# A tile's block products in two halves, two column groups at a time, with the order of all engines laid out anew

## The chip, the cores and the metric

The kernel runs on the 8 cores of one Trainium2 chip as one program, with no traffic between the cores. The time is the device time of the slowest core in microseconds (us). The engines are named PE (TensorE, matmuls; its weight loads are listed apart as PEld), DVE (VectorE), ACT (ScalarE), POOL (GpSimd) and SP (SyncE, which issues the transfers).

## The reference, cut to what matters

A block of a network in macaron form: half a feed-forward step, a state-space mixer, and half a feed-forward step again, each on a layer norm of the running `x` of shape (2, 2048, 256).

```python
x = x + 0.5 * ffn(layernorm(x))        # sigmoid(x w1) * (x w2), then w3; weights rounded to -1, 0, 1
x = x + mixer(layernorm(x))
x = x + 0.5 * ffn(layernorm(x))
# mixer: z, xBC, dt = split(h @ W_in * mup); xBC = silu(causal conv of 4 taps); dt = softplus(dt + bias)
# 64 heads of 8 channels, a state of 128 per channel:
state = state * exp(-dt * exp(A_log)) + (dt * x_t) outer B_t
y_t   = state . C_t + D * x_t
# out = (y * silu(z)) scaled by its root mean square, times norm_w, @ W_out
```

## The kernel before, in words

Each core computes 512 of the 4096 tokens and, for the state that reaches them, works through up to three units of 512 tokens ahead of its own ("light" units, u = 0 to 2; its own is u = 3). First come the feed-forward passes 0 to 3 (`up`, `sig`, `hid`, `hhi`, `hlo`, `down`, `res`) and, overlapping with them, the projections of the mixer (`c`, `dt`, `z`), the convolutions on DVE (`conv`), and the light units' state (`X`, `B`, `ds`, `state`). Then come `decays` 0 to 19: PE sums logarithms through masks into two banks by turns, and ACT takes the exponential (line 1092) into `dec` and `L`.

Then the core's own 512 tokens go through four tiles of 128 tokens, t = 0 to 3. A tile is cut into 4 blocks of 32 tokens (`NB` = 4, `BLK` = 32), and its output is the sum of four things: `skipx` (line 1196, D times x), `yst` (line 1149, what the state brings), `yoff` (line 1159, earlier blocks of the tile) and `diag` (line 1182, inside a block). For `diag`, DVE's `m` (line 1290) multiplies L by the masked products Gd of B and C into one tile M of 128 x 2048, and ACT's `xb` (line 1237) spreads dt times x into XB by 16 copies. For every one of 16 heads of a quarter and every block c there is then one product with 32 columns of M as weights; block c writes the partitions 32 c to 32 c + 31 of the bank YIN, through the array's column group c, and the loop runs over the heads outside and the four blocks inside. A tile's `y` adds YIN and the sum of the others, `gate` multiplies by silu(z), `turn` (line 1206) transposes it, `out` (line 1219) projects it, and `fin` adds it to x. `bg` (lines 1128 to 1133) makes the products of B and C, `g` (lines 1279, 1281) masks them, `xt` (line 1116) and `xdt` bring x into tokens and times dt, `tds`, `sd` and `s` carry the state on to the next tile, `t1`, `t2` and `sum` scale yst and yoff and add them.

M, XB, Gd and YIN are there once, so `m` of a tile waits for the tile before's `diag` (`yin_r`), `xb` too, `g` waits for `m` (`m_r`), and `y` waits for `diag`.

After the tiles, the last feed-forward runs in two passes of 256 tokens (`up.4`, `up.5`, `down.4`, `down.5`), beginning with the transposes `T.4.0` and `T.4.1` (line 701) as soon as tiles 0 and 1 are done.

The order of work on PE, DVE, ACT and POOL is written out by hand in a table, `ORDER`, one list for each engine; each step waits for semaphores that its function names. The banks in which the projections and transposes land are assigned by a small program that goes through PE's list.

Of the kernel before, what the change touches and what calls it, by code (L numbers as in the profile page):

```python
# [82 lines left out]
def parsed(text):  # L83
# [5 lines left out]
        wsum.0 wsum.1 keep.0 T.0.0 T.0.1 keep.1 keep.2 wsum.2 up.0.0 up.0.1 up.0.2 T.1.0 up.0.3 T.1.1 up.0.4  # L89
        up.0.5 down.0.0 down.0.1 up.1.0 down.0.2 wnorm.0.0 up.1.1 down.0.3 down.0.4 up.1.2 down.0.5 T.2.0 T.2.1  # L90
        up.1.3 up.1.4 down.1.0 down.1.1 up.1.5 down.1.2 up.2.0 T.3.0 up.2.1 t.0.0 up.2.2 t.0.1 down.1.3 T.3.1
        down.1.4 down.1.5 dt.0.0 c.0.0 up.2.3 c.0.1 up.2.4 down.2.0 c.0.2 down.2.1 up.2.5 down.2.2 c.0.3 up.3.0
        c.0.4 down.2.3 up.3.1 down.2.4 up.3.2 down.2.5 t.1.0 up.3.3 t.1.1 seg.0.0 up.3.4 dt.1.0 X.0.0 X.0.1
# [1548 lines left out]
```

## Time and profile before

| what | us |
|---|---|
| median of the runs (233.1 to 234.0) | 233.36 |
| the profiled execution | 233.31 |
| its span on the slowest core | 231.8 |
| PE busy, share of the span | 196.0, 85% |
| ACT busy | 177.9, 77% |
| DVE busy | 176.9, 76% |
| POOL busy | 142.7, 62% |

The span runs from the first to the last instruction of the slowest core, here core 7; some 1.5 us of the time lie outside of it. The cores' spans lie between 229.9 and 231.8 us, and TensorE's granted clock was full on all of them (0.996 or more of 2.4 GHz). Busy time of PE counts matmuls as in flight, whose ends are modelled.

### The profile page before, as it was taken

Reading aid. Unit: us, or ns where it says so; the run is one execution under the profiler, and the core shown is the slowest. Engines: PE = TensorE matmul, PEld = TensorE weight load, DVE = VectorE, ACT = ScalarE, POOL = GpSimd, SP = SyncE. Lnnn points to the kernel's source line nnn. Section 1 sums busy time; section 2 is a strip of 40 time slices with the busy share of each in tenths; the row PEclk is TensorE's granted clock in tenths of the full one; section 3 lists DMA queues with packets and bytes.
Section 4 is the critical chain, followed back from the end, with each engine's and each line's share of the span. In section 5 each row is a group of like instructions: output and inputs, shape, how many; then the busy total and the mean of one; then the engine's idle time right before and its main releaser. Section 6 shows DMA issues by size and latency. Waiting matters only on the chain.

```text
span 231.8 us, 6105 instructions; the slowest of 8 cores (229.9 to 231.8 us)
## 1 busy us (share of the span) xinstructions
PE 196.0 (85%) x1889; PEld 124.8 (54%) x1889; DVE 176.9 (76%) x417; ACT 177.9 (77%) x356; POOL 142.7 (62%) x167
## 2 busy tenths in 40 slices
PE   0039889999999989889679778789998989799994
PEld 0037346665746545555356333466656747577772
DVE  0188887976599999699988999999675766956432
ACT  0464789999889958889977989989897791857760
POOL 6030799895598878999789400320559968643551
PEclk9999999999999999999999999999999999999999
DMA  5999540000000000000000000000000000000002
GB/s 115 255 272 274 154 62 6 0 3 0 0 3 3 0 0 3 1 3 3 0 1 3 0 0 3 3 0 3 0 0 7 4 3 3 0 3 3 3 4 91
DMA packets 9456, 7.47 MB, mean 32 GB/s; under 512 B 4752, under 2 KB 8528, under 8 KB 9424
## 3 DMA queue, kind: packets, MB, share of 16 engines
q1 hardware_dynamic: 9424, 7.07, 12.2%
q8 instruction: 16, 0.26, 0.5%
q14 instruction: 16, 0.13, 0.2%
HBM read 6.55 MB, written 0.52 MB: 31 GB/s over the span
## 4 chain that ended last, share of the span: by engine, by line
PE 60%; issue 11%; DVE 10%; POOL 6%; ACT 6%; DMA 5%; SPq 0%; DVEq 0%; ACTq 0%; POOLq 0%
PE bank L537 17%; PE bank L571 9%; DMA dec<-w2T_in 5%; PE bank L724 3%; PE bank L1182 3%; PE bank L1081 3%; PE bank L701 3%; PE bank L1219 2%; PE bank L715 2%; POOL shared L675 2%; PE bank L1159 2%; DVE xc_light L1006 2%; PE bank L1149 2%; PE bank L580 2%; PE bank L1196 2%
## 5 line engine op out<-in xcount | busy, mean ns | idle before, releaser
L537 PE MATMUL bank<-shared,w12T 128*128 128x512 f16 x176 | 41.4, 379 | 1.5 <-DVE shared L660 1.4
L1006 DVE SCALAR_TENSOR_TENSOR xc_light<-bank,cw,xc_light 128x509 f32<-128x509 f32 (+2 forms) x45 | 33.5, 745 | 0.5 <-issue 0.2
L675 POOL TENSOR_TENSOR shared<-shared 128x512 f16<-128x512 f32 (+1 forms) x24 | 28.6, 1195 | 4.4 <-ACT shared L669 4.3
L724 PE MATMUL bank<-xnT,wi 128*128 128x512 f16 x126 | 29.8, 379 | 1.7 <-DVE seam L979 1.6
L537 PEld LDWEIGHTS bank<-shared,w12T 128*128 128x128 f16 x176 | 16.8, 98 | 19.3 <-issue 2.4
L571 PE MATMUL bank<-w3T,shared 128*128 128x256 f16 (+1 forms) x192 | 24.0, 272 | 0.2 <-POOL shared L675 0.2
L660 DVE SCALAR_TENSOR_TENSOR shared<-bank,shared 128x512 f32<-128x512 f32 (+1 forms) x24 | 16.4, 684 | 7.9 <-ACT shared L651 5.6
L571 PEld LDWEIGHTS bank<-w3T,shared 128*128 128x128 f16 (+1 forms) x192 | 18.4, 97 | 6.4 <-issue 1.5
L1237 ACT ACTIVATE XB<-xdt 32x128 f32<-32x128 f32 x64 | 19.6, 307 | 2.3 <-PE bank L1182 1.6
L724 PEld LDWEIGHTS bank<-xnT,wi 128*128 128x128 f16 x126 | 11.9, 98 | 14.4 <-issue 3.1
L487 POOL TENSOR_TENSOR rstdF<-vepsF,mhalf 128x4 f32<-128x4 f32 (+2 forms) x7 | 6.2, 886 | 20.3 <-DVE vepsF L478 20.3
L651 ACT ACTIVATE shared<-bank 128x512 f32<-128x512 f32 (+1 forms) x24 | 14.2, 591 | 5.7 <-PE bank L537 5.5
L669 ACT ACTIVATE shared<-shared 128x512 f16<-128x512 f32 (+1 forms) x24 | 14.6, 622 | 2.8 <-DVE shared L660 2.8
L1355 POOL TENSOR_TENSOR xu<-xdt,dec 128x512 f32<-128x512 f32 x12 | 16.7, 1420 | 0.0
L461 DVE BATCH_NORM_STATS2 statsF<-x 128x6 f32<-128x256 f32 x20 | 7.2, 411 | 10.9 <-DMA x<-x_in 10.6
L805 ACT ACTIVATE xc_light<-bank,cb,cw 128x509 f32<-128x509 f32 x15 | 11.5, 767 | 4.0 <-PE bank L724 2.9
L587 PE MATMUL bank<-wsum,ones 128*128 128x1 f32 x6 | 1.4, 302 | 14.5 <-ACT zs L1527 14.5
L907 POOL TENSOR_TENSOR xc_light<-xc_light,g 128x512 f32<-128x512 f32 x10 | 12.7, 1271 | 0.8 <-ACT g L901 0.6
L1006 DVE SCALAR_TENSOR_TENSOR xc<-bank,cw,xc 128x509 f32<-128x509 f32 (+2 forms) x18 | 12.6, 739 | 0.2
L942 POOL TENSOR_TENSOR dt_e<-dts,expA 128x256 f32<-128x256 f32 x3 | 2.2, 733 | 16.1 <-DVE dts L936 16.0
L1290 DVE TENSOR_TENSOR M<-shared,Gd 128x2048 f32<-128x2048 f32 x4 | 10.3, 2580 | 2.2 <-ACT shared L1092 1.5
L537 PE MATMUL bank<-xnT,w12T 128*128 128x256 f16 x88 | 11.3, 272 | 0.6 <-DVE xnT L636 0.5
(203 smaller groups left out, 516.2 us busy)
## 6 DMA issues: line engine op xcount, KB each, us to landing
x<-x_in SPq DMA_DIRECT2D x4, 512.0 KB, 13.1
xc<-W_in_in SPq DMA_DIRECT2D x1, 1344.0 KB, 15.4
M<-w1T_in SPq DMA_DIRECT2D x1, 704.0 KB, 6.3
dec<-w2T_in SPq DMA_DIRECT2D x1, 704.0 KB, 11.3
xu<-w3T_in SPq DMA_DIRECT2D x1, 640.0 KB, 11.2
wo<-W_out_in SPq DMA_DIRECT2D x1, 512.0 KB, 5.5
out<-x SPq DMA_DIRECT2D x2, 256.0 KB, 2.2
zs<-mup_in SPq DMA_DIRECT2D x1, 256.0 KB, 12.6
```

The source lines that it names most:

```text
L537: ins = nc.tensor.matmul(dst[0:n, :], w12T[:, k, col:col + n], xsplit[f][j][:, k, 0:pass_tokens(f)], start=(k == 0 and j == 0), stop=(k == ...
L571: ins = nc.tensor.matmul(dst, hsplit[f // SPLIT][j][0:n, m, at:at + P], w3T[0:n, m, :], start=(m == 0 and j == 0 and t % 2 == 0), stop=(m ...
L651: nc.scalar.activation(dst, src, ACT.Sigmoid, scale=1.0 / XS).then_inc(sig_ready, 1)
L660: nc.vector.scalar_tensor_tensor(out=dst, in0=src, scalar=HS, in1=factor, op0=ALU.mult, op1=ALU.mult).then_inc(hid_ready, 1)
L669: nc.scalar.activation(high, src, ACT.Copy).then_inc(hhi_ready, 1)
L675: nc.gpsimd.tensor_tensor(low, src, high, ALU.subtract).then_inc(hlo_ready, 1)
L724: ins = nc.tensor.matmul(dst[:], wi16[jw][:, k, col:col + P], xnT[:, jx, k, :], start=(i == 0), stop=(i == len(PRODUCTS) - 1))
L805: nc.scalar.activation(dst[:, TAPS - 1:], src[:, TAPS - 1:], ACT.Identity, scale=cw[:, n, TAPS - 1:TAPS], bias=cb[:, n:n + 1]).then_inc(ci ...
L907: nc.gpsimd.tensor_tensor(dst, dst, csig[at % 2], ALU.mult).then_inc(silu_l, 1)
L1006: ins = nc.vector.scalar_tensor_tensor(out=dst[:, shift:], in0=src[:, 0:UNIT - shift], scalar=cw[:, n, tap:tap + 1], in1=dst[:, shift:], o ...
L1237: ins = nc.scalar.activation(XB[q * BLK:(q + 1) * BLK, c, :, q * HP:(q + 1) * HP], xdt[t % 2][c * BLK:(c + 1) * BLK, q * P:(q + 1) * P].re ...
L1355: ins = nc.gpsimd.tensor_tensor(by_head(xu[:, i, :]), src, heads_bc(dec[:, U_1 + i, t, :]), ALU.mult)
```

## The change

`m` and `diag` get a part, 0 or 1. Part 0 covers the blocks 0 and 1, part 1 the blocks 2 and 3. `m.t.part` makes 128 x 1024 of M, and waits only for the same part of the tile before's product; `diag.t.part` runs over the 16 heads outside and its two blocks inside. The number of products and what each reads and writes stay. The semaphores `m_r` and `yin_r` count two for a tile, so XB, Gd and `y` wait for both parts.

All four lists of `ORDER` are laid out anew, from the first pass on; the steps in them are the same but for the halves. Of the part around the tiles, PE's and DVE's list and the end of ACT's read as shown.

```diff
-        def pe_tile_diag(pe, t):
+        def pe_tile_diag(pe, t, part):
-            pe.wait_ge(m_r, t + 1)
+            pe.wait_ge(m_r, 2 * t + part + 1)
             pe.wait_ge(xb_r, t + 1)
             for h in range(HQ):
-                for c in range(NB):
+                for c in range(part * NB // 2, (part + 1) * NB // 2):
...
@@ act_tile_xb @@
-                act.wait_ge(yin_r, t)
+                act.wait_ge(yin_r, 2 * t)
...
@@ dve_tile_g @@
-                dve.wait_ge(m_r, t)
+                dve.wait_ge(m_r, 2 * t)
...
-        def dve_tile_m(dve, t):
+        def dve_tile_m(dve, t, part):
+            half = NB // 2
+            c0, cols = part * half, slice(part * half * HQ, (part + 1) * half * HQ)
...
-                dve.wait_ge(yin_r, t)
+                dve.wait_ge(yin_r, 2 * (t - 1) + part + 1)
...
-            nc.vector.tensor_tensor(M[:].rearrange("p i (c h) -> p i c h", c=NB),
-                                    L[:, :, t, :].rearrange("p i (c h) -> p i c h", c=NB),
+            nc.vector.tensor_tensor(M[:, :, cols].rearrange("p i (c h) -> p i c h", c=half),
+                                    L[:, :, t, cols].rearrange("p i (c h) -> p i c h", c=half),
...
@@ dve_tile_y @@
-            dve.wait_ge(yin_r, t + 1)
+            dve.wait_ge(yin_r, 2 * t + 2)
```

```diff
@@ tensor @@
-        decays.15 X.2.0 z.3.0 X.2.1 X.2.2 c.3.5 ct.2.0 decays.16 X.2.3 B.2.0 z.3.1 xt.0 decays.17 ds.2.0 bg.0
-        decays.18 decays.19 skipx.0 tds.0 xt.1 yst.0 yoff.0 z.3.2 xt.2 bg.1 diag.0 yst.1 yoff.1 tds.1 turn.0
-        skipx.1 z.3.3 bg.2 diag.1 yoff.2 yst.2 out.0 skipx.2 bg.3 xt.3 diag.2 turn.1 tds.2 out.1 yst.3 skipx.3
-        turn.2 yoff.3 diag.3 T.4.0 out.2 T.4.1 turn.3 up.4.0 up.4.1 out.3 up.4.2 tt.0 up.4.3 up.4.4 down.4.0
+        seg.2.0 decays.16 ct.2.0 decays.17 z.3.0 X.2.0 B.2.0 c.3.5 X.2.1 X.2.2 X.2.3 z.3.1 decays.18 xt.0 ds.2.0
+        decays.19 bg.0 skipx.0 yst.0 xt.1 yoff.0 tds.0 xt.2 z.3.2 bg.1 diag.0.0 diag.0.1 yst.1 yoff.1 xt.3 z.3.3
+        skipx.1 tds.1 bg.2 turn.0 diag.1.0 diag.1.1 out.0 yst.2 yoff.2 skipx.2 tds.2 bg.3 diag.2.0 turn.1
+        diag.2.1 out.1 yst.3 turn.2 yoff.3 skipx.3 diag.3.0 T.4.0 diag.3.1 T.4.1 out.2 turn.3 up.4.0 up.4.1
@@ vector @@
-        xwl.2.1 xwl.2.0 ct.2.0 xwl.2.2 conv.3.5.0 xwl.2.3 conv.3.5.1 conv.3.5.2 conv.3.5.3 xdt.0 state.2 g.0 m.0
-        xdt.1 t2.0 t1.0 g.1 s.0 xdt.2 y.0 gate.0 m.1 t2.1 t1.1 g.2 ms.0 s.1 y.1 gate.1 t2.2 m.2 t1.2 g.3 xdt.3
-        fin.0 ms.1 m.3 y.2 s.2 gate.2 fin.1 stats.F.4 aggr.F.4 var.F.4 t1.3 t2.3 y.3 xlo.4.0 gate.3 ms.2 xlo.4.1
+        state.2 g.0 m.0.0 xdt.1 m.0.1 t2.0 s.0 t1.0 g.1 xdt.2 m.1.0 y.0 gate.0 t2.1 t1.1 m.1.1 xdt.3 g.2 ms.0
+        s.1 y.1 m.2.0 gate.1 t1.2 fin.0 t2.2 m.2.1 s.2 g.3 ms.1 m.3.0 y.2 gate.2 fin.1 stats.F.4 aggr.F.4
+        var.F.4 t1.3 t2.3 m.3.1 xlo.4.0 y.3 ms.2 gate.3 xlo.4.1 fin.2 stats.F.5 aggr.F.5 ms.3 var.F.5 hid.4.0
@@ scalar @@
-        decays.10 decays.11 decays.12 decays.13 seg.2.0 decays.14 decays.15 csig.2.4 z.3.0 csig.3.0 csig.3.1
-        c.3.5 csig.3.2 csig.3.3 B.2.0 z.3.1 csig.3.4 csig.3.5 decays.16 decays.17 w3last decays.18 btok.0
-        decays.19 xb.0 z.3.2 btok.1 xb.1 sqr.0 btok.2 z.3.3 gt.0 xb.2 sqr.1 gt.1 btok.3 xb.3 gt.2 apply.F.4
+        decays.12 decays.13 c.3.4 decays.14 decays.15 seg.2.0 decays.16 csig.2.4 csig.3.0 z.3.0 csig.3.1
+        csig.3.2 B.2.0 c.3.5 csig.3.3 csig.3.4 decays.17 z.3.1 csig.3.5 decays.18 decays.19 btok.0 xb.0 z.3.2
+        btok.1 xb.1 sqr.0 z.3.3 btok.2 gt.0 xb.2 sqr.1 gt.1 btok.3 xb.3 apply.F.4 sqr.2 xhi.4.0 gt.2 xhi.4.1
```

## Rows read from the trace of the kernel before

**Rows 1.** Table of stretches: microseconds from the start, length, each engine's busy time (instructions).

```profile
105.00:150.00 45.00, 36.30 (x241) 20.25 (x238) 42.72 (x119) 40.19 (x78) 24.15 (x25) 1.00 0.01 1
...
160.00:174.68 14.68, 14.68 (x148) 8.78 (x147) 9.81 (x16) 13.16 (x31) 7.28 (x8) 1.00 0.01 2
174.68:209.15 34.47, 31.11 (x731) 21.92 (x718) 24.81 (x42) 23.00 (x68) 25.08 (x21) 1.00 0.01 3
```

**Rows 2.** Timeline of PE around the tiles: start, length, what, count, idle before.

```profile
170.34 1.06 PE L1149 MATMUL bank<-S,xc 128*32 128x512 f32 x8
...
172.19 1.47 PE L715 MATMUL bank<-wi,xnT 128*128 128x512 f16 x6
...
174.68 1.47 PE L1182 MATMUL bank<-XB,M 128*32 128x32 f32 x87
176.79 0.79 PE L1182 MATMUL bank<-XB,M 128*32 128x32 f32 x40 [0.63 <-issue]
...
177.40 1.08 PE L1149 MATMUL bank<-S,xc 128*32 128x512 f32 x7
...
183.61 2.07 PE L1182 MATMUL bank<-XB,M 128*32 128x32 f32 x128
185.58 1.06 PE L1159 MATMUL bank<-xu,Goff 128*32 128x512 f32 x6
187.43 0.62 PE L1159 MATMUL bank<-xu,Goff 128*32 128x512 f32 x1 [0.79 <-issue]
...
189.26 1.99 PE L1219 MATMUL bank<-wo,gT 128*128 128x256 f32 x8
...
193.38 2.06 PE L1182 MATMUL bank<-XB,M 128*32 128x32 f32 x128
195.37 0.66 PE L1206 MATMUL bank<-identf,g 128*128 128x128 f32 x4
...
196.92 1.97 PE L1219 MATMUL bank<-wo,gT 128*128 128x256 f32 x8
200.15 1.06 PE L1149 MATMUL bank<-S,xc 128*32 128x512 f32 x8 [1.26 <-DVE S L1324]
...
203.55 2.01 PE L1182 MATMUL bank<-XB,M 128*32 128x32 f32 x128
205.49 0.44 PE L701 MATMUL bank<-identf,xn_ffn 128*128 128x128 f32 x2
...
209.15 1.91 PE L537 MATMUL bank<-xnT,w12T 128*128 128x256 f16 x16 [0.47 <-DVE xnT L636]
```

**Rows 3.** The diagonal's records in diag.3: shortest, median and longest duration in ns.

```profile
L1182 PE MATMUL bank<-XB,M x128: 193/221/227, 203.6 to 205.3; 128*32 128x32 f32 x128
```

**Rows 4.** Stretches at diag.3's start, PE on line 1182 only: (x records in flight).

```profile
203.57:203.60 0.03, 0.03 (x8) 1.00 0.00 0
203.60:203.63 0.03, 0.03 (x8) 1.00 0.00 0
203.63:203.66 0.03, 0.03 (x12) 1.00 0.00 0
203.66:203.69 0.03, 0.03 (x12) 1.00 0.00 0
```

**Rows 5.** The line of M on DVE: shortest, median and longest duration in ns.

```profile
L1290 DVE TENSOR_TENSOR M<-shared,Gd x4: 2283/2436/3167, 169.2 to 195.6; 128x2048 f32<-128x2048 f32 x4
```

**Rows 6.** Timeline of ACT ahead of the first tile's product.

```profile
164.26 0.63 ACT L897 ACTIVATE xc<-xc 128x512 f32<-128x512 f32 x1 [0.87 <-DVE xc L1006]
164.91 1.28 ACT L1092 ACT_TABLE_LOAD   x1
166.20 1.08 ACT L1092 ACTIVATE shared<-bank 128x512 f32<-128x512 f32 x2
167.17 0.41 ACT L1536 ACTIVATE w3last<-w3T 64x256 f32<-64x256 f16 x1
...
168.88 5.08 ACT L1237 ACTIVATE XB<-xdt 32x128 f32<-32x128 f32 x16
```

More of the change, by code:

```diff
@@ L88 @@
     "tensor": parsed("""
[L89 to L93, printed above, removed]
@@ L99 @@
-        decays.18 decays.19 skipx.0 tds.0 xt.1 yst.0 yoff.0 z.3.2 xt.2 bg.1 diag.0 yst.1 yoff.1 tds.1 turn.0
-        skipx.1 z.3.3 bg.2 diag.1 yoff.2 yst.2 out.0 skipx.2 bg.3 xt.3 diag.2 turn.1 tds.2 out.1 yst.3 skipx.3
-        turn.2 yoff.3 diag.3 T.4.0 out.2 T.4.1 turn.3 up.4.0 up.4.1 out.3 up.4.2 tt.0 up.4.3 up.4.4 down.4.0
-        tt.1 down.4.1 up.4.5 down.4.2 up.5.0 up.5.1 down.4.3 up.5.2 down.4.4 up.5.3 up.5.4 down.4.5 down.5.0
-        up.5.5 down.5.1 down.5.2 down.5.3 down.5.4 down.5.5
+        wsum.0 wsum.1 keep.0 T.0.0 T.0.1 keep.1 keep.2 wsum.2 up.0.0 up.0.1 up.0.2 up.0.3 T.1.0 T.1.1 down.0.0
@@ new lines @@
+        up.0.4 down.0.1 up.0.5 down.0.2 up.1.0 down.0.3 wnorm.0.0 up.1.1 down.0.4 down.0.5 T.2.0 T.2.1 up.1.2
+        up.1.3 down.1.0 up.1.4 down.1.1 up.1.5 T.3.0 down.1.2 T.3.1 up.2.0 down.1.3 up.2.1 t.0.0 down.1.4 t.0.1
+        up.2.2 down.1.5 dt.0.0 c.0.0 c.0.1 up.2.3 up.2.4 c.0.2 down.2.0 up.2.5 down.2.1 up.3.0 c.0.3 up.3.1
+        c.0.4 down.2.2 down.2.3 up.3.2 up.3.3 t.1.0 down.2.4 t.1.1 seg.0.0 down.2.5 X.0.0 up.3.4 dt.1.0 X.0.1
+        X.0.2 up.3.5 X.0.3 c.1.0 c.1.1 down.3.0 down.3.1 down.3.2 c.1.2 down.3.3 down.3.4 down.3.5 c.1.3 t.2.0
@@ L104 @@
+        skipx.1 tds.1 bg.2 turn.0 diag.1.0 diag.1.1 out.0 yst.2 yoff.2 skipx.2 tds.2 bg.3 diag.2.0 turn.1
+        diag.2.1 out.1 yst.3 turn.2 yoff.3 skipx.3 diag.3.0 T.4.0 diag.3.1 T.4.1 out.2 turn.3 up.4.0 up.4.1
+        out.3 up.4.2 up.4.3 tt.0 down.4.0 up.4.4 up.4.5 tt.1 down.4.1 down.4.2 down.4.3 up.5.0 up.5.1 down.4.4
+        up.5.2 down.4.5 up.5.3 up.5.4 down.5.0 up.5.5 down.5.1 down.5.2 down.5.3 down.5.4 down.5.5
     """),
@@ new lines @@
+        xhi.1.0 hhi.0.2 xhi.1.1 hhi.0.3 sig.0.4 wisq sig.0.5 hhi.0.4 sig.1.0 hhi.0.5 apply.F.2 hhi.1.0 sig.1.1
+        wihi xhi.2.0 sig.1.2 hhi.1.1 xhi.2.1 hhi.1.2 sig.1.3 apply.F.3 hhi.1.3 sig.1.4 sig.1.5 xhi.3.0 hhi.1.4
+        apply.M.0 hhi.1.5 sig.2.0 xhi.3.1 t.0.0 t.0.1 sig.2.1 sig.2.2 hhi.2.0 expA dt.0.0 c.0.0 hhi.2.1 c.0.1
+        dts.0.2 dts.0.3 hhi.2.2 sig.2.3 dts.0.4 sig.2.4 c.0.2 hhi.2.3 w3last dts.0.5 csig.0.0 dts.0.6 sig.2.5
+        dts.0.7 csig.0.1 sig.3.0 hhi.2.4 hhi.2.5 c.0.3 sig.3.1 csig.0.2 c.0.4 hhi.3.0 apply.M.1 hhi.3.1 csig.0.3
@@ new lines @@
+        sig.3.2 t.1.0 sig.3.3 t.1.1 seg.0.0 hhi.3.2 dt.1.0 hhi.3.3 csig.0.4 sig.3.4 sig.3.5 c.1.0 c.1.1 dts.1.2
+        dts.1.3 hhi.3.4 dts.1.4 hhi.3.5 dts.1.5 c.1.2 csig.1.0 apply.M.2 csig.1.1 dts.1.6 dts.1.7 c.1.3 B.0.0
+        c.1.4 csig.1.2 t.2.0 t.2.1 apply.M.3 csig.1.3 t.3.0 dt.2.0 csig.1.4 t.3.1 seg.1.0 dt.3.0 dmat c.2.0
+        dts.3.2 dts.2.2 dts.3.3 c.2.1 dts.3.4 dts.3.5 B.1.0 dts.3.6 c.2.2 dts.3.7 dts.2.3 dts.2.4 dts.2.5
+        csig.2.0 csig.2.1 c.2.3 c.2.4 dts.2.6 c.3.0 csig.2.2 c.3.1 dts.2.7 stack.0 csig.2.3 decays.0 decays.1
@@ L154 @@
-        silu.0.0 silu.0.1 hlo.2.4 pow.M.1 make.5 dts.0.14 hlo.2.5 silu.0.2 hlo.3.0 dts.0.17 silu.0.3 xnlo.1.0
-        xnlo.1.1 hlo.3.1 bmask.0 hlo.3.2 dts.1.0 hlo.3.3 dts.1.1 hlo.3.4 bmask.1 hlo.3.5 silu.0.4 silu.1.0
-        pow.M.2 silu.1.1 pow.M.3 silu.1.2 dts.1.14 xnlo.2.0 xnlo.2.1 dts.1.17 silu.1.3 bmask.2 bmask.3 dts.2.0
-        silu.1.4 dts.2.1 dts.2.14 decay.1 dts.2.17 decay.2 xw.0 xu.0 sd.0 xu.1 sum.0 xw.1 sd.1 xu.2 sum.1 xw.2
-        sd.2 rs.0 sum.2 rs.1 xu.3 pow.F.4 sum.3 rs.2 pow.F.5 rs.3 hlo.4.0 pow.F.6 hlo.4.1 hlo.4.2 hlo.4.3
+        make.0 make.1 make.2 pow.F.0 pow.F.1 wimup hlo.0.0 hlo.0.1 make.3 xlo.1.0 hlo.0.2 xlo.1.1 hlo.0.3
@@ new lines @@
+        pow.F.2 hlo.0.4 hlo.0.5 wiscale clear hlo.1.0 pow.F.3 xlo.2.0 hlo.1.1 xlo.2.1 hlo.1.2 pow.M.0 hlo.1.3
+        hlo.1.4 hlo.1.5 xnlo.0.0 xnlo.0.1 hlo.2.0 xlo.3.0 dts.0.0 dts.0.1 make.4 hlo.2.1 make.5 hlo.2.2 xlo.3.1
+        hlo.2.3 silu.0.0 hlo.2.4 pow.M.1 hlo.2.5 dts.0.14 silu.0.1 hlo.3.0 silu.0.2 dts.0.17 silu.0.3 hlo.3.1
+        xnlo.1.0 xnlo.1.1 bmask.0 hlo.3.2 hlo.3.3 dts.1.0 dts.1.1 bmask.1 hlo.3.4 hlo.3.5 pow.M.2 silu.0.4
+        silu.1.0 silu.1.1 pow.M.3 dts.1.14 xnlo.2.0 silu.1.2 xnlo.2.1 dts.1.17 silu.1.3 dts.2.0 silu.1.4 dts.2.1
@@ L159 @@
+        bmask.2 decay.1 bmask.3 dts.2.14 dts.2.17 decay.2 xw.0 xu.0 sd.0 xu.1 sum.0 xw.1 sd.1 xu.2 sum.1 xw.2
+        rs.0 sd.2 sum.2 rs.1 xu.3 pow.F.4 sum.3 rs.2 pow.F.5 rs.3 hlo.4.0 hlo.4.1 pow.F.6 hlo.4.2 hlo.4.3
         hlo.4.4 hlo.4.5 hlo.5.0 hlo.5.1 hlo.5.2 hlo.5.3 hlo.5.4
```

73 lines of the change are left out of this document (30 added, 43 removed).

## The prediction

> **What bounds the kernel now.** I read the page's busy times first: PE leads, then ACT and DVE, close together, an average over unlike stages. So next the table of stretches [rows 1]. From 105 to 150 us DVE is busy 42.72 of 45 us and PE only 36.30: the convolutions on DVE bound that part. From 160 us to the first diagonal product at 174.68 PE is busy for all 14.68 us. From there to the first up projection of the last passes at 209.15 PE works 31.1 of 34.47 us. So where the diff touches the tiles, PE's list of work is the clock, and an edit is worth what it adds to that list plus or minus what it does to the 3.3 us of holes.
>
> PE's timeline names the holes [rows 2]: 0.63 us inside diag.0 and 0.79 us inside yoff.2, both put down to "issue" (nothing that the profile shows was awaited), 1.26 us ahead of yst.3 (DVE's S), 0.47 us ahead of up.4.0; the small rest lies just before that. One stretch is swollen besides: yoff.2 with yst.2 takes 189.26 - 185.58 = 3.68 us, 0.79 of it the hole, where yst.0 with yoff.0 took 172.19 - 170.34 = 1.85. That is about 1.0 us more that goes with the hole.
>
> **What one diagonal product costs.** A tile's product is 128 matmul records (64 products in f32, two records each) and as many weight loads. diag.1 to diag.3 keep PE 2.07, 2.06 and 2.01 us [rows 2]; less the last record's own 0.22 us [rows 3] that is 1.79 to 1.85 us from the first start to the last, 14.1 to 14.6 ns for each of 127 steps, and 57 ns for a round over the four column groups. The next work starts 0.13 us after the last record. The question of the case is what sets the 57 ns: each group by itself, or something that all four share. The start of diag.3, cut into stretches of about 28 ns, tells. No record takes less than 193 ns [rows 3], so in these stretches none ends, each row of [rows 4] counts the records in flight, and a rise is a start: 8, 8, 12, 12. Four start, then for a whole stretch none, then four again. A server shared by all, at 14.3 ns each, would let two start in every stretch. Instead four go out within one stretch, at 7 ns each or less, and then every group seems shut for the rest of its 57 ns.
>
> **The change, part by part.**
>
> *Products in halves, two groups at a time.* The number of products, weight loads and records stays 128 a tile. With blocks 0 and 1 first and 2 and 3 after, a round holds two records instead of four. If a group is shut for 57 ns, 64 rounds take 3.65 us instead of 32 in 1.83: +1.83 us a tile, +7.3 us in four. Bounds: 0, if the 57 ns were a shared cost of four records at 14.3 ns each, so that a round of two took 28.6 ns; +7.3 if they belong to each group. I take +7.3, by the bursts of [rows 4].
>
> The halves are also separated by turn.1 (tile 2) and T.4.0 (tile 3), work of the whole array, so the array's mode changes four times more. From diag.2 into turn.1 PE's next start comes 1.99 us after diag.2's first, from diag.1 into yoff.2, which keeps the column mode, 1.97 [rows 2]. So a change of mode costs 0.02 us here, 0.1 in four, which I leave out. The Trainium skill's TensorEngine Tiling (Array Packing), Key Properties, says that changing the tiling mode, not just the tile, drains TensorE; with a drain as long as one record's 0.22 us [rows 3] the sum would be 0.9 us more instead of 0.1.
>
> *M in halves.* M costs 2.28 to 3.17 us for 2048 columns [rows 5], so a half costs 1.14 to 1.58. What an instruction costs apart from its columns the trace does not show for M: at least nothing, at most that half an M costs as much as the shortest whole one, +1.1 us a half. I take +0.1 us a tile, near the lower end, since the times differ by 0.9 us at one size, so columns and company set them. DVE works 24.81 of 34.47 us in that stretch [rows 1]; its 9.7 us of idle time hide the 0.4 us, and at the upper end of 1.1 x 8 = 8.8 us they would be all but gone and each M half could come late. The gain is that m(t+1).0 waits only for diag(t).0; in tile 1 DVE's list puts it ahead of y, so it runs under the second half. In tile 2 y.1 stands ahead of m.2.0 and waits for diag.1.1, so m.2.0, gate.1, t1.2, fin.0, t2.2 and m.2.1 queue behind it, and PE's skipx.2, bg.3 and diag.2 wait for some of them; but out.0, yst.2 and yoff.2 give PE about 3.6 us of work meanwhile.
>
> *XB.* ACT copies XB(t) in 5.08 us [rows 6], and may begin only when both halves of diag(t-1) are done, so with a hand-off of about 0.15 us at either end (an estimate, by the 0.13 us above) 5.4 us pass from one product to the next. PE's own work in between, from [rows 2]: after diag.0 it was 183.61 - 177.40 = 6.2 us, and xt.3 (about 0.5) joins it: 6.7. After diag.1 it was 193.38 - 185.58 = 7.8, less the hole and the swelling 6.0; xt.3 leaves and tds.2 (about 1.0) joins: 6.5. After diag.2 it was 203.55 - 195.37 = 8.2, less the hole 6.9; turn.1 and tds.2 (196.92 - 195.37 = 1.55) leave: 5.4. XB is hidden behind the first two and just even with the third; without that cover it would add what is missing, no more.
>
> *The order of the tiles.* xt.3 stands earlier, T.4.0 fills a place inside diag.3, and yst.3 no longer waits behind the 3.17 us M, as s.2 stands ahead of m.3.0 and y.2 on DVE. I let the 1.26 us hole and the 0.47 us one go. The two "issue" holes come in or after long runs of short instructions; at half the pace there is time to hide them, and the swollen 1.0 us with them. Walking PE's list from 174.7 with a product of 3.7 us (3.65 and the last record's way, less what overlaps): diag.0 to 178.4, 6.7 to 185.1; diag.1 to 188.8, 6.5 to 195.3; diag.2 with turn.1 to 199.5, 5.4 to 204.9; diag.3 with T.4.0 to 209.0; then T.4.1, out.2 and turn.3 (209.15 - 205.49 less holes and T.4.0, 2.7): up.4.0 at 211.7, +2.5. The other way round, by sums, 31.1 - 1.0 + 7.3 = 37.4 against 34.47 is +2.9, and 0.3 for hand-offs at XB.3 makes +3.2. I take +3.0. If nothing is recovered it is +7.3. From up.4.0 on the list is the same work in nearly the same order, and I count nothing.
>
> *ACT's order ahead of the tiles.* The exps of the decays and the silus of csig and z need different tables, and each change shows as a load of 1.28 us [rows 6]. Before, decays.16 to 19 follow the last csig in one run. After, decays.17 stands alone between csig.3.4 and z.3.1, and csig.3.5 is followed by decays.18: two loads more, +2.57 us on ACT, while w3last (0.41 us) leaves and decays.16 (some 0.5) moves ahead of the silus. XB.0 ended at 168.88 + 5.08 = 173.96 and diag.0 started at 174.68, so 0.7 us of the rest is covered; csig.3.5 also comes up to 2 us later, and PE's bg.0 and yst.0 wait for it, with everything behind them. PE has ds.2.0 and decays.19 to do meanwhile, so I count +0.5 us. Bounds: 0, covered wholly; +2.2 (2.57 - 0.41), on the path wholly. In the trace a load follows the silu at once (164.26 + 0.63 to 164.91) and the exp follows the load at once [rows 6]. The Trainium skill's ScalarE: Activation LUTs, What ACT_TABLE_LOAD costs, adds a drain and puts a switch at 2.66 us; by that two more would be 5.3 us on ACT rather than 2.57, and the sum up to 2.7 us higher. The trace disagrees here.
>
> *The rest of the order* is shuffled from the first pass on, with the same steps. On DVE, which bounds 105 to 150 us, nothing is added. I count 0, with 1.5 us either way: PE has 8.7 us of holes there [rows 1] that a better order might use, and DVE 2.3 us that a worse one might add to.
>
> **Sum.** The profiled execution took 233.31 us (span 231.8), the median of the runs is 233.36. 233.3 + 3.0 + 0.5 = **236.8 us**; without what the order recovers, 233.3 + 7.3 + 2.2 = 242.8.
>
> **The rivals.**
> (1) *The pace is shared.* If a round of two groups takes half of a round of four, the product costs what it did, and M's early half and the new order are pure gain: 3.3 less the two "issue" holes, 1.9 us, less 0.5 for the tables: 233.3 - 1.9 + 0.5 = 231.9; with the "issue" holes gone too, 230.5. It decides from a round of two under about 35 ns. For it: 57 ns is also just four times 14.3. Against: the bursts of four with silence between them.
> (2) *The dearer product is paid for by the order.* +7.3 stays, but all holes, the swollen stretch, and 2 us ahead of the tiles are recovered: 233.3 + 7.3 - 3.3 - 1.0 - 2 = 234.3, no change. For it: every engine's list is new, and PE's holes at 105 to 150 us are large. Against: DVE is full there and loses no work.
> (3) *ACT becomes the bound of the tiles.* XB, now begun after a longer product, with the tables: each tile is then 5.1 + 3.7 + 0.3 plus the ACT steps between, about 0.6, that is 9.7 us, about what PE's list needs with the product (6.7, 6.5 or 5.4 and 3.7: 10.4, 10.2, 9.1). It would decide in the third tile alone and add 0.6 us, or 1.7 if the tables are on the path as well: 238.5 at most. For it: XB has no cover in the third tile. Against: there is cover in the others.
>
> **Chances and range.** That a group has its own 57 ns I give 0.82, (1) 0.18. Of the 0.82, 0.70 ends slower ((3) included), from 234.6 to 239.4, and 0.12 is (2). Of (1) 0.15 is faster and 0.03 lands near no change. About 0.5% (1.2 us) is what a measurement of this kernel can tell from no change. So faster 0.15, same 0.15, slower 0.70. The range 232.0 to 239.4 takes in (2) and (3) and leaves out most of (1) and the far ends, less than 2 in 10.
>
> **What would show it.** Each diag half with 64 records should take 1.8 to 1.9 us, and records should start in pairs every 57 ns; at about 0.95 us a half, (1) holds and the prediction is wrong by its main term. The "issue" holes inside diag.0 and yoff.2 should be gone. ACT should show two table loads more ahead of XB.0, which should end near 175. up.4.0 should start near 212.5 and the last work on PE end some 3.5 us later than now. If diag.0 itself starts earlier or later than 174.7 by over 1 us, the reshuffle ahead of the tiles has done what I counted as nothing.

## The result, and the profile after

The changed kernel takes 238.67 us (median of four runs, 237.75 to 239.14) against 233.55 us of the kernel before on the same chips (233.1 to 234.0): a ratio of 1.0214 [1.0177, 1.0252]. The profiled execution took 238.62 us, with a span of 237.1 us on its slowest core and 236.7 on core 7, the core whose rows were read before. So it is slower by 5.1 us, where the forecast was 3.5 us and 236.8. All times and ratios, here and in the tables, leave out executions in which cores of a die ran at a lower granted clock.

Where the time went can be told on core 7 by three marks on PE: the first up projection, the first diagonal product, and the first up projection of the last passes.

| core 7, us | before | after | difference | forecast |
|---|---|---|---|---|
| first up projection starts | 21.39 | 21.44 | +0.05 | 0 |
| from there to diag.0 | 153.29 | 155.08 | **+1.8** | +0.5 |
| diag.0 to up.4.0 | 34.47 | 37.45 | **+3.0** | +3.0 |
| up.4.0 to the end of PE's last work | 19.27 | 19.43 | +0.2 | 0 |

The tiles came out as forecast. The part ahead of them did not.

**The tiles.** PE's timeline of the changed kernel, to be held against [rows 2] (start, length, what, count, idle before):

```profile
176.52 3.52 PE L1183 MATMUL bank<-XB,M 128*32 128x32 f32 x122
...
186.80 3.67 PE L1183 MATMUL bank<-XB,M 128*32 128x32 f32 x128
190.41 1.99 PE L1220 MATMUL bank<-wo,gT 128*128 128x256 f32 x8
...
196.79 2.02 PE L1183 MATMUL bank<-XB,M 128*32 128x32 f32 x64
198.74 0.66 PE L1207 MATMUL bank<-identf,g 128*128 128x128 f32 x4
199.33 2.02 PE L1183 MATMUL bank<-XB,M 128*32 128x32 f32 x64
...
206.86 2.04 PE L1183 MATMUL bank<-XB,M 128*32 128x32 f32 x64
208.83 0.44 PE L702 MATMUL bank<-identf,xn_ffn 128*128 128x128 f32 x2
209.20 2.02 PE L1183 MATMUL bank<-XB,M 128*32 128x32 f32 x64
...
213.50 0.63 PE L1207 MATMUL bank<-identf,g 128*128 128x128 f32 x4 [0.19 <-issue]
213.97 1.91 PE L538 MATMUL bank<-xnT,w12T 128*128 128x256 f16 x16
```

A whole product now keeps PE 3.67 us instead of 2.06, a half 2.02 to 2.04. The holes of [rows 2] are gone; between diag.0 and up.4.0 PE has one left, of 0.19 us. The table of the start of diag.3's second half shows the pace (from, to, length, PE busy, x records in flight), as [rows 4] did:

```profile
209.24:209.27 0.03, 0.03 (x2) 1.00 0.00 0
209.27:209.30 0.03, 0.03 (x4) 1.00 0.00 0
209.30:209.33 0.03, 0.03 (x4) 1.00 0.00 0
209.33:209.36 0.03, 0.03 (x6) 1.00 0.00 0
```

The count rises by two in every second stretch of 28 ns, where before it rose by four. The silence between two bursts has stayed; only half as many records go out in a burst. A half measures 1.80 us from its first start to its last (median over the cores), that is 28.6 ns for each of 63 steps, and 57 ns for a round of two. M's line costs the same in halves as it did whole [rows 5]:

```profile
L1294 DVE TENSOR_TENSOR M<-shared,Gd x8: 1214/1219/1730, 170.5 to 206.7; 128x1024 f32<-128x1024 f32 x8
```

**Ahead of the tiles.** ACT's timeline has the two added table loads, as foreseen:

```profile
163.44 1.28 ACT L1093 ACT_TABLE_LOAD   x1
164.74 0.60 ACT L1093 ACTIVATE shared<-bank 128x512 f32<-128x512 f32 x1
165.35 1.28 ACT L810 ACT_TABLE_LOAD   x1
166.65 0.69 ACT L810 ACTIVATE zs<-bank,wi_scale 128x512 f32<-128x512 f32 x1
167.23 0.62 ACT L898 ACTIVATE xc<-xc 128x512 f32<-128x512 f32 x1
167.87 1.28 ACT L1093 ACT_TABLE_LOAD   x1
...
170.37 5.10 ACT L1238 ACTIVATE XB<-xdt 32x128 f32<-32x128 f32 x16
```

XB.0 ends at 175.47, 1.5 us later than [rows 6] had it. But PE works without a hole from 159.39 to diag.0 at 176.52, so nothing waited for ACT there: the loads cost nothing. The Trainium skill's ScalarE: Activation LUTs, What ACT_TABLE_LOAD costs, gives a switch 2.66 us with its drain; the rows show 1.28 us and the next instruction right behind, and the measurement decides.

The time was lost much earlier. This is the table of stretches of the kernel before, for the part ahead of [rows 1]'s last two stretches (length, then busy time and instructions of PE, its weight loads, DVE, ACT, POOL):

```profile
21.40:60.00 38.60, 36.95 (x222) 21.72 (x223) 31.07 (x75) 33.52 (x59) 30.32 (x30) 1.00 0.21 47
60.00:105.00 45.00, 42.03 (x307) 25.25 (x305) 39.83 (x98) 37.92 (x66) 38.80 (x44) 1.00 0.01 2
```

And of the kernel after:

```profile
21.40:60.00 38.60, 37.33 (x231) 22.66 (x232) 29.11 (x75) 33.78 (x60) 31.91 (x30) 1.00 0.16 35
60.00:105.00 45.00, 40.35 (x288) 23.64 (x287) 40.17 (x97) 36.88 (x64) 39.20 (x44) 1.00 0.01 2
105.00:150.00 45.00, 37.26 (x248) 20.88 (x246) 42.31 (x116) 40.85 (x78) 23.45 (x24) 1.00 0.01 2
```

DVE, which bounds the later stretches of this part, idles 38.60 - 29.11 = 9.5 us by 60 us, where before it was 38.60 - 31.07 = 7.5. From 60 to 150 it idles 90 - 82.48 = 7.5 us, before 90 - 82.55 = 7.5 [rows 1]. So on core 7 DVE idles 2.0 us more by 60 us and does not make it up by 150. PE did no less by then (37.33 against 36.95); what differs is which steps came first.

The other cores bear out the first half of this and not all of the second. Counted from each core's own first up projection, DVE idles 9.4 to 9.6 us in the first 38.6 us on all eight cores, and before it was 7.4 to 7.5. But on cores 1, 2 and 6 it idles 2.1 us less than before in the 45 us behind that, so that after 128.6 us only 0.2 to 0.3 us are left, and diag.0 still comes 1.4 to 1.5 us late (1.6 to 1.8 on the others). There four small multiplications of `wo` took 2.9 us together, against 1.13 on core 1 before, and a step that is held counts as busy. Idle time alone is therefore not the whole account.

Two places in that stretch show steps that wait or are held. The timeline of the kernel after, DVE, ACT and POOL together:

```profile
34.34 2.44 ACT L827 ACTIVATE wi<-xc 128x2688 f16<-128x2688 f32 x1
...
36.89 0.60 ACT L652 ACTIVATE shared<-bank 64x512 f32<-64x512 f32 x1
...
37.66 0.68 DVE L661 SCALAR_TENSOR_TENSOR shared<-bank,shared 64x512 f32<-64x512 f32 x1 [2.36 <-ACT shared L652]
...
40.53 3.99 DVE L479 TENSOR_SCALAR vepsF<-mvF 128x4 f32<-128x4 f32 x1
40.55 0.54 POOL L845 TENSOR_TENSOR wi_scale<-wi_norm,mhalf 128x1 f32<-128x1 f32 x1
...
42.72 1.80 DVE L683 SCALAR_TENSOR_TENSOR x<-bank,x 128x512 f32<-128x512 f32 x2
43.34 1.16 POOL L676 TENSOR_TENSOR shared<-shared 128x512 f16<-128x512 f32 x1
```

The same places in the kernel before:

```profile
34.20 0.59 ACT L651 ACTIVATE shared<-bank 64x512 f32<-64x512 f32 x1 [0.27 <-PE bank L537]
...
34.69 2.43 ACT L826 ACTIVATE wi<-xc 128x2688 f16<-128x2688 f32 x1
...
35.95 0.68 DVE L660 SCALAR_TENSOR_TENSOR shared<-bank,shared 64x512 f32<-64x512 f32 x1 [1.15 <-POOL shared L675]
...
38.85 1.17 POOL L675 TENSOR_TENSOR shared<-shared 128x512 f16<-128x512 f32 x1
38.91 1.13 DVE L478 TENSOR_SCALAR vepsF<-mvF 128x4 f32<-128x4 f32 x1
...
40.12 0.69 DVE L660 SCALAR_TENSOR_TENSOR shared<-bank,shared 128x512 f32<-128x512 f32 x1
```

First, ACT's long pass over wi (2.44 us) stood behind the sigmoid of a half-height tile and now stands ahead of it; DVE's step on that tile waits 2.36 us for ACT, where before it waited 1.15 us for POOL. Second, a tiny addition on DVE (vepsF, 128x4) spans 3.99 us and DVE's next step begins 2.19 us after it; before, 1.13 us and 1.21. The time for which vepsF is held counts as busy, so it comes on top of the idle 2.0 us. These are readings; neither place was changed by itself.

### The profile page after: what moved, and what is told of

Read it like the earlier page. It is cut to its first block, busy times and chain, and to the rows that moved or that the text cites. A ratio compares the mean times of both kernels' runs of the same rounds, so it can differ in the third digit from the quotient of the medians.

```text
span 237.1 us, 6128 instructions; the slowest of 8 cores (234.3 to 237.1 us)
## 1 busy us (share of the span) xinstructions
PE 203.3 (86%) x1889; PEld 131.3 (55%) x1889; DVE 178.6 (75%) x421; ACT 180.4 (76%) x358; POOL 142.6 (60%) x167
## 4 chain that ended last, share of the span: by engine, by line
PE 55%; DVE 16%; issue 14%; DMA 5%; ACT 5%; POOL 3%; DVEq 1%; SPq 0%; POOLq 0%; ACTq 0%
PE bank L538 14%; PE bank L572 7%; PE bank L1183 6%; DMA dec<-w2T_in 5%; PE bank L725 4%; DVE xc_light L1007 3%; PE bank L702 2%; PE bank L1220 2%; DVE xc L1007 2%; DVE seam L980 2%; PE bank L581 2%; PE bank L1197 2%; PE bank L1150 2%; PE bank L716 2%; PE bank L765 2%
## 5 line engine op out<-in xcount | busy, mean ns | idle before, releaser
L676 POOL TENSOR_TENSOR shared<-shared 128x512 f16<-128x512 f32 (+1 forms) x24 | 29.9, 1253 | 4.8 <-ACT shared L670 4.4
L1359 POOL TENSOR_TENSOR xu<-xdt,dec 128x512 f32<-128x512 f32 x12 | 15.2, 1297 | 0.5 <-PE bank L1160 0.5
L1183 PE MATMUL bank<-XB,M 128*32 128x32 f32 x512 | 15.5, 222 | 0.0
L1183 PEld LDWEIGHTS bank<-XB,M 128*32 128x32 f32 x512 | 14.9, 151 | 0.6 <-issue 0.5
```

Of the source, the lines that this page charges most:

```text
L676: nc.gpsimd.tensor_tensor(low, src, high, ALU.subtract).then_inc(hlo_ready, 1)
L1183: ins = nc.tensor.matmul(dst, M[:, :, c * HQ + h], XB[:, c, h, :], start=False, stop=True, tile_position=(0, c * BLK), skip_group_check=True)
L1359: ins = nc.gpsimd.tensor_tensor(by_head(xu[:, i, :]), src, heads_bc(dec[:, U_1 + i, t, :]), ALU.mult)
```

## The experiments

Twelve kernels ran. Each is told by the median over the eight cores of the same three parts, and by the pace of the product (diag.1 from its first start to its last; "half" is one of two).

| kernel | time us | ratio to before | ahead | tiles | tail | product us |
|---|---|---|---|---|---|---|
| before | 233.55 | 1 | 153.28 | 34.32 | 19.27 | 1.85 |
| after | 238.67 | 1.0214 [1.0177, 1.0252] | 155.01 | 37.30 | 19.43 | 3.46, half 1.80 |
| e1_heads | 234.51 | 1.0063 [1.0029, 1.0098] | 154.90 | 33.33 | 19.41 | half 0.91 |
| e2_pairs | 237.30 | 1.0148 [1.0101, 1.0194] | 153.22 | 37.63 | 19.29 | 3.45 |
| e3_splice | 237.07 | 1.0148 [1.0099, 1.0198] | 153.49 | 37.30 | 19.42 | as after |
| e4_splice_heads | 233.33 | 0.9999 [0.9962, 1.0037] | 153.72 | 33.22 | 19.42 | as e1 |
| e5_single | 248.91 | one run | 153.28 | 49.95 | 19.28 | 6.63 |
| e6_turned | 237.38 | 1.0151 [1.0112, 1.0190] | 153.81 | 36.90 | 19.28 | 1.09 |
| e7_tables | 239.67 | 1.0261 [1.0204, 1.0318] | 156.37 | 37.31 | 19.42 | as after |
| e8_all | 235.04 | 1.0067 [1.0034, 1.0101] | 153.98 | 34.11 | 19.43 | half 0.56 |
| e9_turned_L | 235.97 | 1.0113 [1.0084, 1.0143] | 157.25 | 32.85 | 19.27 | 1.09 |
| e10_all_L | 237.43 | 1.0177 [1.0141, 1.0213] | 157.38 | 32.92 | 19.43 | half 0.56 |
| e11_pairs_turned_L | 240.21 | 1.0297 [1.0256, 1.0338] | 159.19 | 34.15 | 19.42 | half 1.01 |
| e12_turned_write | 237.46 | 1.0151 [1.0119, 1.0183] | 153.57 | 36.83 | 19.27 | 1.09 |

Each ratio is to the runs of the kernel before on the same chip.

**e1_heads: halves by heads, four groups a round.** The kernel after, its halves cut the other way: eight heads of all four blocks instead of sixteen heads of two.

```
-            for h in range(HQ):
-                for c in range(part * NB // 2, (part + 1) * NB // 2):
+            for h in range(part * HQ // 2, (part + 1) * HQ // 2):
+                for c in range(NB):
```

> The changed kernel with its order and its halves, but a half is 8 of the 16 heads over all four blocks, so that a round again goes over four column groups. Theory G (a column group takes one record every 57 ns, whatever the others do): a half is 16 rounds of 57 ns, 0.92 us instead of 1.83, PE's list is 7.3 us shorter, of which some 1 to 2 us come back as holes for instructions and waits: 232 to 233.8 us. Rival S (what costs is the halving: two waits, two starts and two ends for each product): halves stay at 1.8 us and the time at 238 to 239 us.

A half fell from 1.80 to 0.91 us, so the pace belongs to a column group: two groups a round is what made the product dear. The total missed, though (234.51 us, expected were 232 to 233.8). The products gave back some 6.8 us (1.6 in each of the two unbroken ones, 1.8 in each of the two split ones), and the tiles gained only 4.0, because holes came back; PE's timeline:

```profile
188.33 1.97 PE L1220 MATMUL bank<-wo,gT 128*128 128x256 f32 x8 [1.17 <-issue]
...
194.68 1.12 PE L1183 MATMUL bank<-XB,M 128*32 128x32 f32 x64
...
206.57 0.41 PE L702 MATMUL bank<-identf,xn_ffn 128*128 128x128 f32 x2 [0.82 <-DVE xnT L637]
```

**e2_pairs: the two-group pace alone.** The kernel before, with M and its product whole and every order of its own; only the product goes through blocks 0 and 1 for all heads, and then 2 and 3.

```
-            for h in range(HQ):
-                for c in range(NB):
+            for part, h, in_part in [(p, h, i) for p in range(2) for h in range(HQ) for i in range(NB // 2)]:
+                for c in [part * NB // 2 + in_part]:
```

> The kernel before, with its order and its whole M, but the product runs over blocks 0 and 1 for all heads and then over blocks 2 and 3. Theory G: a product takes 3.7 us instead of 1.97, +7 us, less up to 2.4 us of holes and swelling that the slower pace hides: 238 to 240.5 us. Rival S (the halving costs) or a pace shared by the groups: the product stays at 1.97 us and the time at 233.5 us.

The product measures 3.45 us, +1.6 each and +6.4 in four, but the tiles grew by 3.3 alone: 0.7 us less in all than the low end expected. The remaining holes in PE's timeline:

```profile
200.76 1.06 PE L1149 MATMUL bank<-S,xc 128*32 128x512 f32 x8 [0.69 <-DVE S L1324]
...
211.36 1.91 PE L537 MATMUL bank<-xnT,w12T 128*128 128x256 f16 x16 [0.72 <-DVE xnT L636]
```

Both "issue" holes of [rows 2] are gone here too, in the old order. So what filled them was the slower product, not the new order. What the order and the halves of M are worth together in the tiles is 37.63 - 37.30 = 0.3 us at this pace, and 34.32 - 33.33 = 1.0 us at the pace of four groups (e1).

**e3_splice: the old order ahead of the tiles.** The kernel after, each of the four engines' lists taken from the kernel before up to its first step of the tiles (on PE up to skipx.0, on DVE to xdt.0, on ACT to sqr.0, on POOL to decay.2). The first line of DVE's list, of the kernel after (-) and of this one (+):

```
-        hid.0.0 hid.0.1 quant.2 stats.F.2 aggr.F.2 hid.0.2 var.F.2 hid.0.3 stats.F.3 hid.0.4 hid.0.5 winorm
+        hid.0.0 hid.0.1 quant.2 stats.F.2 hid.0.2 hid.0.3 aggr.F.2 var.F.2 hid.0.4 hid.0.5 stats.F.3 aggr.F.3
...
```

> The changed kernel with the order of before on all four engines up to the first tile, and its own order from there. Theory O (the shuffle ahead of the tiles costs 1.8 us, in the convolutions' part): the first product starts about 1.8 us earlier than in the changed kernel and the time is 236.9 us. Rival (the later start comes with the tiles' own needs, or is chance of the weights' arrival): 238.2 to 239 us.

The part ahead returned to 153.49 us, which is 1.5 of the 1.7 us lost, and the tiles stayed at 37.30. So the reshuffled order of the four lists, taken together, caused the loss. On core 7 the first stretch is the old one again (columns as in the tables above), 31.13 us of DVE's work by 60 us:

```profile
21.40:60.00 38.60, 36.87 (x221) 21.65 (x222) 31.13 (x75) 33.49 (x58) 30.21 (x30) 1.00 0.20 45
```

**e4_splice_heads: e1 and e3 together.**

> Both cures together: the order of before up to the first tile, the changed order in the tiles, halves of 8 heads over four column groups. If the two terms are independent, the stretch ahead of the first product keeps the 153.5 us of the one and the tiles the 33.3 us of the other: 233.0 to 233.6 us, as the kernel before. If one hides the other (the earlier start only lengthens a hole in the tiles): 234.5 us and more.

233.33 us: the two add up (153.72 ahead, 33.22 in the tiles). What is left of the change, its halves without the slow pace and without the new beginning, is worth nothing that can be measured: the tiles gain 1.1 us, the other two parts lose 0.6.

**e5_single: one group a round.** The kernel before, all heads of one block after the other.

```
-            for h in range(HQ):
-                for c in range(NB):
+            for c in range(NB):
+                for h in range(HQ):
```

> The kernel before with the product over one block after the other, so that a round holds one column group. Theory G (a group takes a record every 57 ns): 128 records take 7.3 us from first to last, four products cost 21.6 us more, less some 3 us of holes: 251 to 253 us. If pairs at 3.45 us were the floor of a shared pace, or the array went on as fast with one group as with two: about 3.5 us a product and 237 us.

The product takes 6.63 us, that is 52 ns for each of 127 records, all in one group at a time, and the total of 248.91 us lies under the range that was expected. PE's timeline has one of them whole:

```profile
198.45 6.87 PE L1182 MATMUL bank<-XB,M 128*32 128x32 f32 x128
```

With 1, 2 and 4 groups a round takes 52, 54 (3.45 / 127 x 2) and 58 ns (1.85 / 127 x 4) on average. A server shared by all would have shown 14, 29 and 58. Record by record one group shows the same 57 ns as the halves of two: within a block of e5 nearly all records start 56 to 59 ns apart. Only where one block gives way to the next do a few records of the two groups start between each other, at some 30 ns; that is what brings the average down to 52, and likewise to 54 in the pairs.

**e7_tables: the two table loads away.** The kernel after, with decays.17 right ahead of decays.18 in ACT's list.

```
-        csig.3.2 B.2.0 c.3.5 csig.3.3 csig.3.4 decays.17 z.3.1 csig.3.5 decays.18 decays.19 btok.0 xb.0 z.3.2
+        csig.3.2 B.2.0 c.3.5 csig.3.3 csig.3.4 z.3.1 csig.3.5 decays.17 decays.18 decays.19 btok.0 xb.0 z.3.2
```

> The changed kernel with one step of ACT's list moved: decays.17 stands right ahead of decays.18, so that two table loads ahead of XB.0 fall away. Account H (PE is busy without a hole from 159 us to the first product, so the loads are hidden): 238.7 us, no change, with XB.0 done about 2.5 us earlier. Rival T (the two loads are what makes the tiles start late): 1.3 to 2.5 us less, 236.2 to 237.4 us.

Both theories missed: it is slower than the kernel after by 1.0 us, all of it ahead of the tiles (156.37 against 155.01). PE's timeline says why:

```profile
168.98 0.60 PE L1082 MATMUL bank<-as,blk_mask 128*128 128x256 f16 x4 [1.40 <-ACT shared L1093]
```

and so does ACT's:

```profile
166.29 0.63 ACT L898 ACTIVATE xc<-xc 128x512 f32<-128x512 f32 x1 [2.24 <-DVE xc L1007]
...
171.20 5.10 ACT L1238 ACTIVATE XB<-xdt 32x128 f32<-32x128 f32 x16
```

PE's decays.19 needs the bank that decays.17's exp reads, and bg.0 with all that follows is queued behind it. ACT meanwhile sat idle 2.24 us for DVE: the early decays.17, with its loads, had stood in that idle time.

**e6_turned and e12_turned_write: the weights of a product side by side.** What is the 57 ns of a group? In M, laid out as [positions, heads], a product's 32 weights stand 256 bytes apart. e6 is the kernel before with M as [heads, positions], so that they are adjacent; DVE then reads L with a step while it writes M in a row. In e12 it is turned about: L read in a row, M written with a step of 128 bytes.

```
-        M = sb("M", [P, BLK, HEADS])
+        M = sb("M", [P, HEADS, BLK])
...
-                    ins = nc.tensor.matmul(dst, M[:, :, c * HQ + h], XB[:, c, h, :],
+                    ins = nc.tensor.matmul(dst, M[:, c * HQ + h, :], XB[:, c, h, :],
```

> The kernel before with M laid out so that the 32 weights of a product lie next to each other instead of 256 bytes apart; DVE reads L with that step instead. Theory W (a group's 57 ns are the loading of spaced weights; the products of bg, whose weights are adjacent, take 32 ns a round): a product takes 1.0 to 1.2 us instead of 1.85, PE's list is 3 us shorter, and with holes coming back the time is 231 to 232.7 us. Rival P (the 57 ns come from adding to the bank in a scattered pattern, which stays): 1.85 us and 233.3 us. M itself may cost DVE more than 2.3 us, which would show on its line.

> The kernel before, its order, and L as it is: only M has a product's 32 weights adjacent, and DVE goes through M in the order of L, reading in one sweep and writing with a step of 128 bytes. If DVE's dearer M came from reading L with a step and not from writing with one: M at 2.3 to 2.6 us, a product 1.1 us instead of 1.85, the stretch ahead of the tiles as before (153.3 us) and the tiles at the 32.9 us that both layouts gave: 231.5 to 232.3 us, faster than both kernels. If writing with a step costs DVE as much as reading did (4 us): 237 us.

The product fell to 1.09 us, 34 ns a round: the spacing of the weights is a large part of a group's pace (256 bytes and adjacent are the only two spacings that ran). But M itself went from 2.44 us [rows 5] to 4.0. M's line in e6 (shortest, median, longest ns):

```profile
L1290 DVE TENSOR_TENSOR M<-shared,Gd x4: 3774/3976/4127, 169.5 to 197.2; 128x2048 f32<-128x2048 f32 x4
```

and in e12:

```profile
L1290 DVE TENSOR_TENSOR M<-shared,Gd x4: 3784/3988/4229, 167.6 to 195.1; 128x2048 f32<-128x2048 f32 x4
```

A step costs DVE the same on either side, and the tiles lose 2.5 to 2.6 us in both. So e12, whose hope was that only reading with a step is dear, came out as its other case said (237.46 us), and e6 missed its 231 to 232.7 us, M having become so much dearer. PE's timeline in e6 shows the wait that took the product's place:

```profile
175.48 0.94 PE L1182 MATMUL bank<-XB,M 128*32 128x32 f32 x87
177.99 0.57 PE L1182 MATMUL bank<-XB,M 128*32 128x32 f32 x41 [1.57 <-issue]
...
202.60 1.07 PE L1149 MATMUL bank<-S,xc 128*32 128x512 f32 x8 [2.32 <-DVE S L1324]
```

**e9_turned_L: L turned too.** e6, with L laid out as M is, so that DVE reads and writes in a row and ACT writes L with a step.

```
-        L = shared[:].rearrange("p (i t h) -> p i t h", i=BLK, t=TILES)
+        L = shared[:].rearrange("p (t h i) -> p i t h", i=BLK, t=TILES)
```

> The kernel before with M and L both laid out with a product's 32 columns adjacent: ACT writes L with a step instead, DVE reads and writes M in one sweep. If only DVE's reading of L with a step of 1024 bytes made M dear, M costs 2.3 us again, a product 1.1 us instead of 1.85, and PE's list is 3 us shorter, of which 1 to 2 us come back as holes: 231.3 to 232.4 us. Rival (DVE's writing order or Gd's made M dear, or ACT's exps get longer by writing with a step): M or the exps stay above, 234 us and more.

M is back at 2.29 us, though its other factor Gd is read as in e6, so it was the step through L that made M dear. The tiles gain 1.5 us, the product still at 1.09. But ACT's sixteen exps pay. M's line and theirs in e9:

```profile
L1290 DVE TENSOR_TENSOR M<-shared,Gd x4: 2282/2292/2759, 173.4 to 197.9; 128x2048 f32<-128x2048 f32 x4
L1092 ACT ACTIVATE shared<-bank x16: 1037/1082/1142, 146.7 to 172.1; 128x512 f32<-128x512 f32 x16
```

and in the kernel before:

```profile
L1092 ACT ACTIVATE shared<-bank x16: 591/597/619, 147.0 to 168.4; 128x512 f32<-128x512 f32 x16
```

0.49 us more in each, and 4.0 us more ahead of the tiles. So the time, 235.97 us, fell to the rival.

**e8_all, e10_all_L, e11_pairs_turned_L: the same layouts on the changed kernel.** e8 is e4 with M turned, e10 is e4 with M and L turned, e11 is the kernel after with both.

> The order of before up to the first tile, the changed order in the tiles, halves of 8 heads over four column groups, and M with adjacent weights. Theory W: half of 64 records takes 0.5 to 0.6 us instead of 0.91, 231 to 232.5 us. Rival P: as without the adjacent weights, 233.2 us.

> The order of before up to the first tile, the changed order in the tiles, halves of 8 heads over four column groups, M and L both with adjacent columns. If M's halves cost 1.2 us and a half of the product 0.56 us: 231 to 232.3 us, at or under the kernel before with both layouts. Rival as before: 234 us and more.

> The changed kernel itself, two column groups at a time and its own order, with M and L both with adjacent columns. If a group's time is what its own weights cost (34 ns a record with adjacent ones), a half of 64 records takes 32 rounds of 32 to 34 ns, 1.0 to 1.1 us instead of 1.8, PE's list in the tiles is 3 us shorter and 1 us comes back: 236 to 237 us. If two groups with adjacent weights were held by something else at 57 ns a round: 238.7 us.

They repeat both sides of the trade, and all three missed the times that were hoped for: in e8 a half of M takes 2.00 us instead of 1.22, and in e10 and e11 the part ahead is 3.7 and 4.2 us longer than with L as it was (e4 and after). In e11 a half of two groups takes 1.01 us, 32 ns a round: the round follows the spacing of a group's weights and hardly the number of groups. But whichever engine writes or reads with the step pays for it, and none of the three beats the kernel before.

## Why the prediction was right or wrong, point by point

- *PE's list is the clock in the tiles, and each group has its own 57 ns.* Held. Bursts of two with the same silence (trace after), 0.91 us for a half with four groups (e1), 3.45 us for two groups in the old kernel (e2), 6.63 us for one (e5). Rival (1) is out. The forecast of 1.8 to 1.9 us a half came as 1.80; a whole product grew by 1.6 rather than 1.83 us, +6.4 instead of +7.3, since records overlap where the first half gives way to the second (e5).
- *A mode change costs 0.02 us, M's halves 0.1 a tile.* Nearly. From the first start of a half to the start of the whole-array work behind it it is 1.94 to 1.97 us (198.74 - 196.79 = 1.95), 0.15 more than the half's own 1.80, where the hand-off was counted as 0.13. The unbroken product of diag.1 took 190.41 - 186.80 = 3.61 to the next work, so the split ones of tiles 2 and 3 cost 2 x 1.95 - 3.61 = 0.3 us more each, 0.6 in all, of which the prediction had 0.1. Half of the 0.3 is the second hand-off; the other half, 2 x 1.80 - 3.46 = 0.14 us, is that overlap, which a split product does not have. The Trainium skill's TensorEngine Tiling (Array Packing), Key Properties, has the array drained at a change of mode; the rows leave 0.15 us for hand-off and drain together. M's halves cost 1.22 us each, half of 2.44, so they add nothing.
- *The order recovers the holes; tiles +3.0.* The size was right (+3.0: products dearer by 6.4 + 0.6 = 7.0 us, 4.0 recovered, where 7.3 less 4.3 was forecast), the reason only in part, and the size by some luck. The holes were refilled, but e2 shows that most of that needs no new order: with the old one 6.4 us of dearer products lengthen the tiles by 3.3, so 3.1 come back. A longer product gives every other engine time to catch up. The prediction credited the new order with the hole ahead of yst.3 and the one ahead of up.4.0; e2 keeps 0.69 and 0.72 us at these places and still ends within 0.3 us of the kernel after.
- *Two table loads: +0.5.* Missed, by size: they cost 0 on PE's path, and taking them away cost 1.4 us ahead of the tiles (e7), since the early decays.17 was what PE's list needed.
- *The rest of the order: 0 with 1.5 either way.* This is the step that failed, the term that was mis-sized. It measured +1.8 us on core 7, outside its own bounds, and +1.7 by the median of the cores; e3 takes 1.5 us of it back by the old order alone. The prediction named DVE as the bound of that part and argued that the steps stayed the same. But the same steps do not make the same time: by 60 us DVE idles 2.0 us more than before, and small steps of its own are held longer. That this idle and held time is what reaches diag.0, and that the long ACT step ahead of a short one that DVE needs begins it, fits the rows and was not tested by itself. The prediction's last check (diag.0 over 1 us from 174.7) is the one that showed it.
- *From up.4.0 on: 0.* +0.2.
- *Rival (2),* the dearer product paid for by the order: out, since the part ahead lost time. *Rival (3),* ACT as the bound of the tiles: out, PE's only hole in the tiles is 0.19 us long.

So 238.67 instead of 236.8: +1.3 ahead of the tiles (1.8 for the order instead of 0.5 for the tables), +0.2 behind them, and 0.4 by which the slowest core is behind core 7 in the execution after, where core 7 itself was the slowest before.

Open is what makes up the 31 to 36 ns that a group still needs with adjacent weights, which single steps of the new order cost the 1.8 us, and whether there is a layout with adjacent weights for which no engine pays.

## What to carry to other kernels

Work packed into the four column groups of the array should go round all four: split it by something else (here the heads), not by group, as a round lasts about as long with one as with two or four. When a hand-written order is replaced, don't price the stretch that isn't meant to change by its steps alone, and look at what its bounding engine waits for; the same steps in another order cost 1.8 us here. And an engine's cheaper stretch is worth only what its neighbours can follow: of 6.4 us of products added (e2) and 6.8 taken back (e1), 3.3 and 4.0 reached the end of the tiles.

## What the runs showed of the hardware

- **The spacing of the stationary operand's columns.** 128x32 weights in f32 at 256 bytes from column to column: 52 to 58 ns a round on average, for one, two and four groups. Adjacent: 31 to 36 ns, for two groups a round (e11) as for four (e6, e8).
- **Steps on DVE and ACT.** A multiplication over 128x2048 f32 took 2.3 to 2.4 us as a median with both in a row and 4.0 us with one input's read stepped by 1024 bytes or the write by 128; an exp from a bank of 128x512 f32 took 0.60 us in a row and 1.08 us with its write stepped by 128.
- **The "issue" hole comes at a count.** In the kernel before it came after 87 records of the first product [rows 2], in e6 after 87 too, though the product ran at 34 instead of 57 ns a round; work went on 2.1 us (176.79 - 174.68) and 2.5 us (177.99 - 175.48) after the product's start. On all eight cores of both runs it is after 87 records, and work goes on after 1.8 to 2.4 us and 2.5 to 3.1 us. In the kernel after, whose first 87 records take 2.3 us, no hole shows. That fits instructions that arrive late rather than an engine that pauses; it was not tested by itself.
- **A small DVE step held by POOL.** The 128x4 addition vepsF takes 0.16 us as a median. In the kernel after it began at 40.53, with POOL's run of four instructions (40.55 to 44.50), and ended at 44.52; in the kernel before it began at 38.91 and ended at 40.04, with POOL's instruction of 38.85 to 40.02. The Trainium skill's SBUF — State Buffer, Who interferes with whom, says that DVE's tensor_scalar can, in a two-port mode, contend with POOL for a shared pair of ports, one being blocked while the other holds it. The ends agree with that in both kernels, and in e3, with the old order, it takes 1.13 us again; whether this step ran in such a mode no run here shows.
